# Perceiver block with experts: the end of the kernel shared out anew between VectorE, GpSimd, TensorE and ScalarE

## The chip, the cores and the metric

One Trainium2 chip, one of its cores. The metric is the device time of one execution in microseconds (us), the median of the runs shown. TensorE is PE in the rows, VectorE DVE, ScalarE ACT, GpSimd POOL and SyncE SP; ACTq and SPq are the DMA queues of ScalarE and SyncE, whose issues stand in the trace as rows of their own.

## What is computed

`x` is [32, 64, 512] (2,048 tokens of 512 features) and `ctx_1024` [32, 1601, 512]. Cut to what matters:

```python
x = x + xattn(layernorm(x), ctx_1024)        # cross attention
x = x + recurrence(layernorm(x))             # gated recurrence, 64 steps
x = x + ffn(layernorm(x))                    # 8 experts, 2 for each token
# ffn: top-2 of softmax(x @ gate_w.T); for expert e: y_e = (silu(x @ Wg_e) * (x @ Wu_e)) @ Wd_e
# out[token] = x[token] + w0 * y_first[token] + w1 * y_second[token]
```

All inputs and the output are float32. Only the last line, the sum of a token's own row and its two weighted expert rows, is touched by the change.

## The kernel before

The program runs cross attention, the recurrence and then `experts` (L1956). Tokens are sorted by expert into rows in HBM, and `experts` walks 39 token tiles of 128 rows (`TILES`, the number that suffices for any routing). For each tile PE makes three products of float32r matmuls in three parts (high and low halves of both sides, 12 matmuls of 128 x 512 for each product): `f_G` (gate), `f_U` (up) and `f_Dn` (down), with four transposes into `f_TH` between (`turn_h`). ACT applies Silu to `f_G` and takes the high half `f_hH` of `f_TH`; DVE multiplies, takes the low half `f_hL` (`low_h`) and copies `f_Dn` to `f_yt` (`take_y`), which SP stores as 128 rows of `y_rows` (`routed_y`) in HBM. PE is one step ahead, so that `down(t - 1)` comes behind the two products of tile t. Behind tile 38 come `turn_h(38)` and `down(38)` alone.

**The end.** The tokens themselves stay in SBUF as `x2`, 16 tiles k = 0 to 15 of [128, 512] (`x` in the rows). A token's two expert rows are fetched by indirect DMAs (`gather`, one for a token tile, 128 rows of 2 KB = 256 KB, issued by POOL on its own queue) into `y[i * 16 + k]`, i = 0 for the row with the lower place and i = 1 for the other; these buffers lie in the weights' memory, so the rows call them `w_high` and `w_low`. The first gathers (i = 0) may start when all experts but the last are stored, the second ones (i = 1) when the last expert's rows are. POOL's order is written out by hand (from L2090 on): it runs the gathers of i and its own additions. An own addition is two instructions, a product `y * weight` (L2104) and a sum into `x2` (L2108). POOL adds the first rows of tiles 0 to 8 (`FIRSTS` = 9) and the second rows of tiles 0 to 3 (`POOLS` = 4), and stores tiles 0 to 3 itself, one DMA of 256 KB for a tile (L2119). In round i = 1 it issues gathers 0 and 1, then for each own tile: the next own gather, product, sum, store, and three of the twelve gathers of the others (tiles 4 to 15).

**DVE** does the rest, behind everything else that it has: after `low_h(38)` and `take_y(38)` it waits for `dve_in`, one semaphore on which the 7 first gathers of tiles 9 to 15 and the 12 second gathers of tiles 4 to 15 are all counted, and then runs `second(4)` to `second(15)` (L2365), with `first(9)` to `first(15)` (L2357) among them, 19 instructions `x2 = y * weight + x2`.

**SP and ACT** store tiles 4 to 15 by `store_rows` (L2011), even ones by SP and odd ones by ACT, each tile as four DMAs of 32 rows (64 KB), one for each of the tile's four time steps. Each tile waits for `dve_added`. At the end both wait until their stores have landed.

The lines around it:

```python
for k in range(POOLS, TOKEN_TILES):          # DVE, L2367
    if FIRSTS <= k + 1 < TOKEN_TILES:
        first(k + 1)
    second(k)
```

Of the kernel before, what the change touches and what calls it, by code (L numbers as in the profile page):

```python
# [1955 lines left out]
def experts(nc, sh, ident, ex, rt, out):  # L1956
    D, C, E, F, SLOTS, PARTS = sh.D, sh.C, sh.E, ex.F, ex.SLOTS, ex.PARTS
    TOKEN_TILES, ST = sh.N // P, P // sh.B
    POOLS, FIRSTS, LEAD = 4, 9, 3
    EPS = 1e-9  # L1960
# [3 lines left out]
    with ExitStack() as stack:  # L1964
        def sb(name, shape, dt=F32):
            return stack.enter_context(nc.sbuf_tensor(name, shape, dt))
# [22 lines left out]
        weight = [sb(f"c_weight{i}", [P, TOKEN_TILES]) for i in range(2)]  # L1989
        stored = [sb(f"c_stored{s}", [P, 2], I32) for s in range(2)]  # L1990

        y = [t[:, (E - 1 - i) % SLOTS, part, c].bitcast(F32) for t in (high, ex.low) for i in (2, 1)
             for part in range(PARTS) for c in range(C)][0:2 * TOKEN_TILES]

        G, U, Dn, TX, TH = (psum(n) for n in ("f_G", "f_U", "f_Dn", "f_TX", "f_TH"))

        w_parts, w_high, tile_done = ex.w_parts, ex.w_high, sem("tile_done")
# [6 lines left out]
        place_step, places_made = sem("c_place_step"), sem("c_places_made")  # L2004
        own_in, dve_in = [[sem(f"c_own_in{i}{s}") for s in range(LEAD)] for i in range(2)], sem("c_dve_in")
        weighted, pool_added, first_added, dve_added = sem("c_weighted"), sem("c_pool_added"), sem("c_first_added"), sem("c_dve_added")
# [3 lines left out]

        def store_rows(eng, half):  # L2011
            mine = range(POOLS + half, TOKEN_TILES, 2)
            for k in mine:
                eng.wait_ge(dve_added, k - POOLS + 1)
                for t in range(ST):
                    eng.dma_start(out[:, k * ST + t, :], rt.x2[t * sh.B:(t + 1) * sh.B, k, :]).then_inc(dve_out[half], 16)
            eng.wait_ge(dve_out[half], 16 * ST * len(mine))

# [3 lines left out]
        @block.sync  # L2022
        def _(sp):
            last_row = rt.rows - P

            def load(t, s):
                r = entry(sp, rt.row_i, t, 0, last_row)
                for q in range(QUADS):
                    part = rt.x_rows[bass.ds(r, P), q * P:(q + 1) * P].rearrange("(a j) e -> j a e", a=QUADS)
                    sp.dma_start(xz[s][q * Q:(q + 1) * Q], part).then_inc(x_in[s], 16)  # L2030

            def store(t, s):
                rows = bass.ds(t * P if isinstance(t, int) else sp.snap(t * P), P)
# [12 lines left out]
            body(0, 0, True)
            with sp.Fori(0, TILES // 2 - 1) as i:
                body(2 * i + 1, 1, True)
                body(2 * i + 2, 0, True)
            body(TILES - 2, 1, False)  # L2050
            body(TILES - 1, 0, False)
            store(TILES - 1, 0)
            store_rows(sp, 0)
            for s in range(2):
                sp.wait_ge(y_out[s], 16 * ((TILES + 1 - s) // 2))

        @block.gpsimd
        def _(pool):
# [28 lines left out]
            for i in range(2):  # L2087
# [7 lines left out]
                def gather(k):  # L2095
                    pool.indirect_dma_start(out=y[i * TOKEN_TILES + k], out_offset=None, in_=rt.y_rows,  # L2096
                                            in_offset=bass.IndirectOffsetOnAxis(ap=place[i][:, k:k + 1], axis=0)
                                            ).then_inc(own_in[i][k % LEAD] if k < own else dve_in, 16)

# [11 lines left out]
                for k in range(LEAD - 1):  # L2111
                    gather(k)
                for k in range(own):
                    if k + LEAD - 1 < own:
# [11 lines left out]
        def _(pe):  # L2126
# [48 lines left out]
            down(TILES - 1)  # L2175

        @block.scalar
        def _(act):
# [26 lines left out]
            body(TILES - 2, 1, True)  # L2205
            body(TILES - 1, 0, False)
            take_h(TILES - 1)
            store_rows(act, 1)

        @block.vector  # L2210
        def _(dve):
# [136 lines left out]
            body(TILES - 1, 0, TILES // 2 - 1, None)  # L2348
            low_h(TILES - 1)
            take_y(TILES - 1, 0, TILES // 2)  # L2350

            dve.wait_ge(weights_made, 2)
            dve.wait_ge(dve_in, 16 * (TOKEN_TILES - FIRSTS) + 16 * (TOKEN_TILES - POOLS))

            def first(k):
# [10 lines left out]

            for k in range(POOLS, TOKEN_TILES):  # L2367
                if FIRSTS <= k + 1 < TOKEN_TILES:
                    first(k + 1)
                second(k)  # L2370
# [47 lines left out]
```

## Time and profile before

| | us |
|---|---|
| median of 3 runs | 1279.78 |
| fastest, slowest of them | 1279.63, 1280.62 |
| the profiled execution's own time | 1280.72 |
| its span, first to last instruction | 1279.0 |
| PE busy in the span | 1183.1 (93%) |
| DVE busy | 761.8 (60%) |
| POOL busy | 593.3 (46%) |
| ACT busy | 451.9 (35%) |

The profile page gives the whole span, and in it PE is the busiest engine. The last PE instruction of this program starts at 1259.57 us, 19 us ahead of the end. All that the change touches lies behind 1223 us, where the second gathers begin. So the page's shares say little here, and the trace is to be read by the microsecond, engine by engine, in the last 56 us. Times of rows are us from the span's start.

### The profile page before, as it was taken

What the parts mean: (1) busy time and instruction counts of PE and PEld (TensorE: products, weight loads), DVE (VectorE), ACT (ScalarE), POOL (GpSimd) and SP (SyncE); (2) the same over time, 40 slices, a digit from 0 to 9 for tenths busy, and PEclk for the clock granted to TensorE, in tenths of its full rate; (3) what the DMA queues carried; (4) which work ended last, traced back from release to release, by engine and by line L of the source; (5) the groups of instructions that cost most, each with busy time, mean ns of one, the idle gap of its engine ahead of it and who ended that gap; (6) DMA issues with size and microseconds to landing.
All of it is one profiled execution on the core that took longest, in us unless ns stands there. A gap on an engine that the chain in (4) does not pass through costs nothing. (4 is left out here: it accounts for less than half of the span.)

```text
span 1279.0 us, 29853 instructions
## 1 busy us (share of the span) xinstructions
PE 1183.1 (93%) x10328; PEld 724.2 (57%) x10329; DVE 761.8 (60%) x1548; ACT 451.9 (35%) x1006; POOL 593.3 (46%) x641
## 2 busy tenths in 40 slices
PE   2899999999999999999989789998499999999993
PEld 1344443444443444444457567776388888888882
DVE  5555567555567555577259768888644444444345
ACT  3434455434455434455135335544121121122110
POOL 1123333223333223333039668897198763540972
PEclk9899999999999999999989799999599999999997
DMA  9645765555764545665555557742214444422556
GB/s 330 239 159 197 240 238 170 175 171 198 238 235 168 177 169 203 238 223 168 179 184 149 163 161 228 238 139 95 88 50 164 154 157 162 138 77 71 161 170 190
DMA packets 127155, 225.49 MB, mean 176 GB/s; under 512 B 11976, under 2 KB 68424, under 8 KB 122992
## 3 DMA queue, kind: packets, MB, share of 16 engines
q1 hardware_dynamic: 110880, 181.32, 42.8%
q0 software_dynamic: 10288, 33.57, 7.8%
q10 hardware_dynamic: 5920, 9.72, 2.4%
q8 instruction: 41, 0.67, 0.2%
q14 instruction: 26, 0.21, 0.0%
HBM read 178.95 MB, written 45.61 MB: 176 GB/s over the span
## 5 line engine op out<-in xcount | busy, mean ns | idle before, releaser
L340 POOL TENSOR_TENSOR wb<-wb,w 128x512 f32<-128x512 f32 x120 | 149.4, 1278 | 330.8 <-ACT wb L526 330.8
L410 PE MATMUL S<-ctxT,x 32*64 32x416 f32 (+1 forms) x4096 | 184.6, 509 | 13.2 <-DVE ctxT L666 13.2
L410 PEld LDWEIGHTS S<-ctxT,x 32*64 32x64 f32 x4096 | 109.3, 133 | 89.9 <-issue 43.3
L648 DVE STREAM_TRANSPOSE ctxT<-ctx_one 128x1024 f32<-128x1024 f32 (+1 forms) x128 | 115.2, 947 | 23.1 <-DMA ctx_one<-in_ctx_dram 22.9
L445 PE MATMUL O<-ctx_one,probsT 128*64 128x512 f32 (+1 forms) x448 | 111.3, 612 | 0.0
L540 ACT ACTIVATE x<-S,w2R,w3R 128x128 f32<-128x128 f32 x256 | 93.6, 492 | 19.5 <-PE S L401 19.5
L2063 POOL TENSOR_TENSOR w_low<-w_low,w_high 128x2048 fp32r<-128x2048 f32 x21 | 96.8, 4612 | 1.7
L2234 DVE TENSOR_TENSOR f_hL<-f_TH,f_hH 128x512 fp32r<-128x512 f32 x39 | 27.0, 691 | 117.6 <-ACT f_hH L2188 117.5
L2193 ACT ACTIVATE sg<-f_G 128x512 f32<-128x512 f32 x39 | 23.3, 598 | 202.0 <-PE f_G L2140 202.0
L2138 PE MATMUL f_G<-w_high,f_xH 128*128 x156 | 62.1, 398 | 17.4 <-DVE f_xL L2228 17.0
L526 ACT ACTIVATE wb<-w,hcb 128x512 f32<-128x512 f32 x120 | 77.5, 746 | 0.0
L1522 PE MATMUL Pb<-w_high 128*32 128x128 f32 x2016 | 69.8, 280 | 6.6 <-DVE w_high L1813 6.5
L592 ACT ACTIVATE ctxT<-S,nmx 128x768 f32<-128x768 f32 (+1 forms) x64 | 37.2, 593 | 105.7 <-DVE nmx L679 105.7
L673 DVE TENSOR_REDUCE mx<-S 128x1 f32<-128x832 f32 x16 | 16.4, 1024 | 94.0 <-PE S L410 94.0
L634 DVE BATCH_NORM_STATS2 stats<-x_sb 128x6 f32<-128x512 f32 x16 | 11.1, 692 | 93.7 <-DMA x_sb<-in_x_dram 93.7
L425 PE MATMUL Y<-wb,hcT 128*64 128x512 f32 x256 | 64.7, 605 | 0.0
L2138 PE MATMUL f_U<-w_high,f_xH 128*128 x156 | 64.5, 414 | 0.0
L1522 PEld LDWEIGHTS Pb<-w_high 128*32 128x32 f32 x2016 | 52.3, 111 | 20.9 <-DVE w_high L1813 17.4
L2138 PE MATMUL f_Dn<-w_high,f_hH 128*128 x156 | 60.8, 390 | 1.6 <-DVE f_hL L2234 1.6
L2081 POOL CAST w_high<-w_low 128x2048 fp32r<-128x2048 f32 x21 | 39.9, 1898 | 47.9 <-DVE c_weight L2330 25.7
L417 PE MATMUL Y<-w,f 128*128 128x512 f32 x128 | 61.9, 606 | 0.0
L2140 PE MATMUL f_G<-w_high,f_xL 128*128 x156 | 61.8, 396 | 0.0
(294 smaller groups left out, 2559.2 us busy)
## 6 DMA issues: line engine op xcount, KB each, us to landing
ctx_one<-in_ctx_dram SPq DMA_DIRECT2D x64, 512.0 KB, 4.5
x<-in_ctx_dram SPq DMA_DIRECT2D x16, 1536.0 KB, 9.5
ctx_two<-in_ctx_dram SPq DMA_DIRECT2D x16, 1536.0 KB
ctx_one<-in_ctx_dram SPq DMA_DIRECT2D x64, 256.0 KB, 5.2
w_low<-_L_ffn_gate_up_proj_dram POOLq DMA_DIRECT2D x10, 1024.0 KB, 8.1
f_xz<-routed_x SPq DMA_DIRECT2D x156, 64.0 KB, 1.9
routed_y<-f_yt SPq DMA_DIRECT2D x39, 256.0 KB
routed_y<-zero SPq DMA_DIRECT2D x24, 256.0 KB, 10.4
```

The costliest lines, as they stand in the source:

```text
L340: pool.tensor_tensor(wb[:, slot, b], wb[:, slot, b], w0[:, c], ALU.add).then_inc(wb_ready, 1)
L410: last = pe.matmul(S[64 * b:64 * b + 64, a, 0:tiles * Q], qr[a * Q:(a + 1) * Q, k, 64 * b:64 * b + 64], ctxT[a * Q:(a + 1) * Q, 0:tiles, b ...
L417: last = pe.matmul(Y[:], lhsT[:, c, :], w12[:, w + c, :], start=False, stop=(w > 0 and c == C - 1))
L425: last = pe.matmul(Y[64 * b:64 * b + 64, :], hcT[s][:, c, 64 * b:64 * b + 64], wb[:, c % 2, b, :], start=c == 0, stop=False)
L445: last = pe.matmul(O[64 * b:64 * b + 64, :], probsT[0:rows, n, 64 * b:64 * b + 64], src[0:rows, i, :], start=(n == 0), stop=(n == JT - 1))
L526: act.activation(wb[:, c % 2, b], w3[:, c], ACT.Copy, scale=hcb[:, c, b:b + 1]).then_inc(wb_step, 1)
L540: act.activation(qr[:, k, :], S[:, e, c * P:(c + 1) * P], ACT.Identity, scale=w3R[:, k:k + 1], bias=w2R[:, k:k + 1]).then_inc(q_ready, 1)
L648: return dve.transpose(ctxT[:, pos:pos + n, b], src[:, i:i + n, :].rearrange("p t (k r) -> p t k r", r=Q))
L1522: last = pe.matmul(Pb[o * B:(o + 1) * B, 0:P], src[:, c, prev, :], WrT[:, c, o * P:(o + 1) * P], start=(c == 0), stop=(c == C - 1))
L2063: pool.tensor_tensor(low, low.bitcast(F32), high[:, e % SLOTS, part].bitcast(F32), ALU.subtract).then_inc(w_parts, 1)
L2138: pe.matmul(bank[:], aH[:, c, :], high[:, slot, part, c, :], start=(c == 0), stop=False)
L2140: last = pe.matmul(bank[:], aL[:, c, :], high[:, slot, part, c, :], start=False, stop=(c == C - 1))
```

## The change

Four edits, all in `experts`.

1. **Tiles 4 to 7 are summed by PE** (`TURNS` = 4). ACT makes four diagonal matrices `diag[i]` = identity times the second weights of tile 4 + i, behind its last Silu and ahead of `take_h(38)`. Behind `down(38)` PE computes, for each of the four tiles, `ident x x2[k]` and adds `diag[i] x y[16 + k]` in PSUM, both plain float32 matmuls, into the banks `f_G`, `f_U`, `f_TX` and `f_TH`. ACT copies each sum from PSUM over `x2[k]` and stores the tile, with the same four DMAs as before.
2. **Stores.** `OTHERS` = 8: DVE's seconds are tiles 8 to 15 only. SP stores tiles 8, 10, 12 and 14. ACT stores tiles 4 to 7 and, one after each, tiles 9, 11, 13 and 15.
3. **DVE's first additions** move: tiles 9 to 12 between `low_h(38)` and `take_y(38)` (`BEFORE_LAST` = 4), tiles 13 to 15 right behind it. The semaphore `dve_in` becomes two, `others_in[0]` and `others_in[1]`, so that the first additions wait for first gathers alone.
4. **POOL, round i = 1**: the twelve gathers of the others are issued right behind own gathers 0 and 1, ahead of all own additions.

```diff
@@ experts @@
-    POOLS, FIRSTS, LEAD = 4, 9, 3
+    POOLS, TURNS, FIRSTS, LEAD = 4, 4, 9, 3
+    OTHERS = POOLS + TURNS
+    BEFORE_LAST = 4
...
+        diag = [sb(f"c_diag{i}", [P, P]) for i in range(TURNS)]
+        sums = [G, U, TX, TH]
...
+        def store_rows(eng, k, done):
+            for t in range(ST):
+                eng.dma_start(out[:, k * ST + t, :], rt.x2[t * sh.B:(t + 1) * sh.B, k, :]).then_inc(done, 16)
+
+        def store_added(eng, k):
+            half = (k - OTHERS) % 2
+            eng.wait_ge(dve_added, k - OTHERS + 1)
+            store_rows(eng, k, dve_out[half])
@@ block.gpsimd @@
                 for k in range(LEAD - 1):
                     gather(k)
+                if i:
+                    for other in range(own, TOKEN_TILES):
+                        gather(other)
                 for k in range(own):
...
-                    for other in range(own + k * others // own, own + (k + 1) * others // own):
+                    for other in range(own + k * others // own, own + (k + 1) * others // own) if not i else ():
                         gather(other)
@@ block.tensor, behind down(TILES - 1) @@
+            pe.wait_ge(others_in[1], 16 * (TOKEN_TILES - POOLS))
+            for i in range(TURNS):
+                k = POOLS + i
+                pe.wait_ge(diag_made, i + 1)
+                pe.wait_ge(pool_added, k + 1)
...
+                pe.matmul(sums[i][:], ident[:], rt.x2[:, k, :], start=True, stop=False)
+                pe.matmul(sums[i][:], diag[i][:], y[TOKEN_TILES + k], start=False, stop=True).then_inc(sum_full, 1)
@@ block.scalar @@
             body(TILES - 1, 0, False)
+            act.wait_ge(weights_made, 2)
+            for i in range(TURNS):
+                act.activation(diag[i][:], ident[:], ACT.Copy, scale=weight[1][:, POOLS + i:POOLS + i + 1]).then_inc(diag_made, 1)
             take_h(TILES - 1)
-            store_rows(act, 1)
+            mine = range(OTHERS + 1, TOKEN_TILES, 2)
+            for i in range(TURNS):
+                k = POOLS + i
+                act.wait_ge(sum_full, i + 1)
+                act.copy(rt.x2[:, k, :], sums[i][:]).then_inc(sum_taken, 1)
+                act.wait_ge(sum_taken, i + 1)
+                store_rows(act, k, act_out)
+                if i < len(mine):
+                    store_added(act, mine[i])
@@ block.vector @@
             low_h(TILES - 1)
+            dve.wait_ge(weights_made, 2)
+            dve.wait_ge(others_in[0], 16 * (TOKEN_TILES - FIRSTS))
+            for k in range(FIRSTS, FIRSTS + BEFORE_LAST):
+                first(k)
+            take_y(TILES - 1, 0, TILES // 2)
+            for k in range(FIRSTS + BEFORE_LAST, TOKEN_TILES):
+                first(k)
+            dve.wait_ge(others_in[1], 16 * (TOKEN_TILES - POOLS))
+            for k in range(OTHERS, TOKEN_TILES):
                 second(k)
```

**ACT, from its last Silu on.** In the kernel before (`f_hH` is `take_h` of tiles 37 and 38; the pattern of a waiting DMA and three more comes six times, for tiles 5, 7, 9, 11, 13 and 15):

```order
L2193 ACTIVATE sg<-f_G 128x512 [waits f_h_ready,f_g_full]
L2188 CAST f_hH<-f_TH 128x512 [waits tile_done,f_h_full] x2
L2016 DMA out_dram<-x 32x512 [waits c_dve_added]
L2016 DMA out_dram<-x 32x512 x3
L2016 DMA out_dram<-x 32x512 [waits c_dve_added]
L2016 DMA out_dram<-x 32x512 x3
L2016 DMA out_dram<-x 32x512 [waits c_dve_added]
L2016 DMA out_dram<-x 32x512 x3
```

In the changed kernel (the pattern from the COPY on comes four times, with the sums of tiles 4, 5, 6 and 7 and, behind each, tile 9, 11, 13 or 15):

```order
L2223 ACTIVATE sg<-f_G 128x512 [waits f_h_ready,f_g_full]
L2218 CAST f_hH<-f_TH 128x512 [waits tile_done,f_h_full]
L2239 ACTIVATE c_diag<-ident,c_weight 128x128 [waits c_weights_made]
L2239 ACTIVATE c_diag<-ident,c_weight 128x128 x3
L2218 CAST f_hH<-f_TH 128x512 [waits tile_done,f_h_full]
L2245 COPY x<-f_G 128x512 [waits c_sum_full]
L2020 DMA out_dram<-x 32x512 [waits c_sum_taken]
L2020 DMA out_dram<-x 32x512 x3
L2020 DMA out_dram<-x 32x512 [waits c_dve_added]
L2020 DMA out_dram<-x 32x512 x3
L2245 COPY x<-f_U 128x512 [waits c_sum_full]
L2020 DMA out_dram<-x 32x512 [waits c_sum_taken]
```

ACT's queue held 24 store DMAs and nothing between them; now it holds 32, with a copy ahead of every eight.

**DVE, behind the last tile's `low_h`** (`f_hL`). Before:

```order
L2234 TENSOR_TENSOR f_hL<-f_TH,f_hH 128x512 [waits tile_done,f_hH_ready]
L2248 COPY f_yt<-f_Dn 128x512 [waits f_y_out0,tile_done]
L2365 SCALAR_TENSOR_TENSOR x<-w_high,c_weight,x 128x512 [waits c_pool_added,c_dve_in,c_weights_made]
L2365 SCALAR_TENSOR_TENSOR x<-w_high,c_weight,x 128x512 [waits c_pool_added] x3
L2357 SCALAR_TENSOR_TENSOR x<-w_high,c_weight,x 128x512
L2365 SCALAR_TENSOR_TENSOR x<-w_low,c_weight,x 128x512 [waits c_pool_added]
L2357 SCALAR_TENSOR_TENSOR x<-w_high,c_weight,x 128x512
L2365 SCALAR_TENSOR_TENSOR x<-w_low,c_weight,x 128x512 [waits c_first_added]
```

Now:

```order
L2279 TENSOR_TENSOR f_hL<-f_TH,f_hH 128x512 [waits tile_done,f_hH_ready]
L2396 SCALAR_TENSOR_TENSOR x<-w_high,c_weight,x 128x512 [waits c_others_in0,c_weights_made]
L2396 SCALAR_TENSOR_TENSOR x<-w_high,c_weight,x 128x512 x3
L2293 COPY f_yt<-f_Dn 128x512 [waits f_y_out0,tile_done]
L2396 SCALAR_TENSOR_TENSOR x<-w_high,c_weight,x 128x512 x3
L2404 SCALAR_TENSOR_TENSOR x<-w_low,c_weight,x 128x512 [waits c_pool_added,c_others_in1]
L2404 SCALAR_TENSOR_TENSOR x<-w_low,c_weight,x 128x512 [waits c_first_added] x7
```

Twelve seconds become eight, and the seven firsts stand ahead of all seconds, four of them ahead of the last copy of `f_Dn`.

**POOL, round i = 1.** Before:

```order
L2096 DMA w_high<-routed_y,c_place 128x512 [waits f_y_out1,c_weights_made,f_y_out0,c_counts_made]
L2096 DMA w_high<-routed_y,c_place 128x512 x2
L2104 TENSOR_TENSOR w_high<-w_high,c_weight 128x512 [waits c_own_in10]
L2108 TENSOR_TENSOR x<-x,w_high 128x512 [waits c_pool_added,c_weighted]
L2119 DMA out_dram<-x 4x32x512 [waits c_pool_added]
L2096 DMA w_high<-routed_y,c_place 128x512 x4
L2104 TENSOR_TENSOR w_high<-w_high,c_weight 128x512 [waits c_own_in11]
L2108 TENSOR_TENSOR x<-x,w_high 128x512 [waits c_pool_added,c_weighted]
L2119 DMA out_dram<-x 4x32x512 [waits c_pool_added]
```

Now:

```order
L2107 DMA w_high<-routed_y,c_place 128x512 [waits f_y_out1,c_weights_made,f_y_out0,c_counts_made]
L2107 DMA w_high<-routed_y,c_place 128x512 x5
L2107 DMA w_low<-routed_y,c_place 128x512 x8
L2107 DMA w_high<-routed_y,c_place 128x512
L2115 TENSOR_TENSOR w_high<-w_high,c_weight 128x512 [waits c_own_in10]
L2119 TENSOR_TENSOR x<-x,w_high 128x512 [waits c_pool_added,c_weighted]
L2133 DMA out_dram<-x 4x32x512 [waits c_pool_added]
L2107 DMA w_high<-routed_y,c_place 128x512
```

Twelve gathers have moved from between the additions to their front; the number of POOL's instructions is the same.

## Rows read from the trace of the kernel before

**Rows 1.** Chain that ended last, from 1250 us: start, us, what

```profile
1256.88 5.82 DMA w_low<-routed_y,c_place
1262.79 2.74 DVE x L2365 x4
1265.53 0.66 DVE x L2357
...
1274.80 0.66 DVEq L1964
```

**Rows 2.** Timeline of POOL, round i = 1: start, us, engine, line, op

```profile
1223.65 0.95 POOL L2096 DMA_INDIRECT w_high<-routed_y,c_place  x1 [2.21 <-DMA routed_y<-f_yt]
1224.91 0.96 POOL L2096 DMA_INDIRECT w_high<-routed_y,c_place  x1 [0.30 <-issue]
...
1227.15 1.05 POOL L2104 TENSOR_TENSOR w_high<-w_high,c_weight 128x512 f32<-128x512 f32 x1
1228.27 1.29 POOL L2108 TENSOR_TENSOR x<-x,w_high 128x512 f32<-128x512 f32 x1
1229.86 0.80 POOL L2119 DMA_DIRECT2D out_dram<-x  x1 [0.30 <-POOL x L2108]
...
1256.88 0.96 POOL L2096 DMA_INDIRECT w_low<-routed_y,c_place  x1 [0.30 <-issue]
```

**Rows 3.** Timeline, the last PE, ACT and DVE work of the expert tiles

```profile
1255.43 0.59 ACT L2188 CAST f_hH<-f_TH 128x512 fp32r<-128x512 f32 x1 [5.28 <-PE f_TH L2132]
1256.05 0.69 DVE L2234 TENSOR_TENSOR f_hL<-f_TH,f_hH 128x512 fp32r<-128x512 f32 x1 [0.36 <-ACT f_hH L2188]
1259.57 0.39 PE L2140 MATMUL f_Dn<-w_high,f_hL 128*128 x1
1260.00 0.69 DVE L2248 COPY f_yt<-f_Dn 128x512 f32<-128x512 f32 x1 [3.26 <-PE f_Dn L2140]
```

**Rows 4.** Timeline of ACT's queue, stores: start, us, xcount issues together

```profile
1264.63 3.29 ACTq L2016 DMA_DIRECT2D out_dram<-x  x7
...
1275.50 0.32 ACTq L2016 DMA_DIRECT2D out_dram<-x  x1
...
1275.50 1.75 ACTq L2016 DMA_DIRECT2D out_dram<-x  x4
```

**Rows 5.** Timeline of SP's queue while ACT's queue stood still

```profile
1272.54 0.89 SPq L2016 DMA_DIRECT2D out_dram<-x  x2
```

**Rows 6.** Timeline of PE, plain float32 matmuls of an earlier stage, and one group

```profile
81.40 1.98 PE L417 MATMUL Y<-w,f 128*128 128x512 f32 x4
66.42 3.70 PE L417 MATMUL Y<-w,hqT 128*128 128x512 f32 x8
...
L417 PE MATMUL Y<-w,f 128*128 128x512 f32 x128 | 61.9, 606 | 0.0
```

**Rows 7.** Groups of ACT by form: count, busy us, mean ns, idle before

```profile
L1092 ACT COPY w_high<-g_W 128x512 f32<-128x512 f32 x4 | 2.3, 578 | 0.0
```

**Rows 8.** Timeline of ACT, an instruction that waits for ACT's own last

```profile
741.09 0.20 ACT L1642 ACTIVATE y_nmean<-y_sum 128x1 f32<-128x1 f32 x1
741.32 0.69 ACT L1644 ACTIVATE w_high<-Yb,y_nmean 128x512 f32<-128x512 f32 x1
```

**Rows 9.** Stretches: us, busy of PE, PEld, DVE, ACT, POOL, granted clock, DMA share, GB/s

```profile
1230.00:1240.00 10.00, 10.00 (x50) 8.27 (x49) 3.68 (x5) 1.79 (x4) 8.08 (x9) 1.00 0.68 207
1260.00:1262.00 2.00, 0.00 (x0) 0.00 (x0) 0.69 (x1) 0.00 (x0) 0.00 (x0) 1.00 0.70 276
1264.00:1266.00 2.00, 0.00 (x0) 0.00 (x0) 2.00 (x4) 0.00 (x0) 0.00 (x0) 0.50 0.56 131
```

**Rows 10.** SP's loads of tile 38's input: issue, median landing, and who reads it

```profile
1230.79 2.88 SPq L2030 DMA_DIRECT2D f_xz<-routed_x  x4
...
f_xz<-routed_x SPq DMA_DIRECT2D x40, 64.0 KB, 1.9
...
1241.59 1.11 DVE L2221 STREAM_TRANSPOSE f_TX<-f_xz 128x512 f32<-128x512 f32 x1
```

More of the change, by code:

```diff
@@ L1995, in experts @@
         G, U, Dn, TX, TH = (psum(n) for n in ("f_G", "f_U", "f_Dn", "f_TX", "f_TH"))
+        sums = [G, U, TX, TH]
+        assert TURNS == len(sums) and OTHERS <= FIRSTS
         w_parts, w_high, tile_done = ex.w_parts, ex.w_high, sem("tile_done")
@@ L2004, in experts @@
         place_step, places_made = sem("c_place_step"), sem("c_places_made")
-        own_in, dve_in = [[sem(f"c_own_in{i}{s}") for s in range(LEAD)] for i in range(2)], sem("c_dve_in")
+        own_in, others_in = [[sem(f"c_own_in{i}{s}") for s in range(LEAD)] for i in range(2)], [sem(f"c_others_in{i}") for i in range(2)]
+        diag_made, sum_full, sum_taken, act_out = sem("c_diag_made"), sem("c_sum_full"), sem("c_sum_taken"), sem("c_act_out")
         weighted, pool_added, first_added, dve_added = sem("c_weighted"), sem("c_pool_added"), sem("c_first_added"), sem("c_dve_added")
@@ L2009, in experts @@
         out_tiles = out.rearrange("b (k t) d -> k t b d", t=ST)
[L2011 to L2017, printed above, removed]
+        def store_rows(eng, k, done):
[5 more added lines that the diff above has]
+            store_rows(eng, k, dve_out[half])
         def entry(eng, tab, t, lo, hi):
@@ L2052, in _ @@
             store(TILES - 1, 0)
-            store_rows(sp, 0)
+            mine = range(OTHERS, TOKEN_TILES, 2)
+            for k in mine:
+                store_added(sp, k)
+            sp.wait_ge(dve_out[0], 16 * ST * len(mine))
             for s in range(2):
@@ L2097, in gather @@
                                             in_offset=bass.IndirectOffsetOnAxis(ap=place[i][:, k:k + 1], axis=0)
-                                            ).then_inc(own_in[i][k % LEAD] if k < own else dve_in, 16)
+                                            ).then_inc(own_in[i][k % LEAD] if k < own else others_in[i], 16)
                 def add(k):
@@ L2175, in _ @@
             down(TILES - 1)
+            pe.wait_ge(others_in[1], 16 * (TOKEN_TILES - POOLS))
[3 more added lines that the diff above has]
+                pe.wait_ge(pool_added, k + 1)
+                if i == 0:
+                    pe.wait_ge(sg_ready, TILES)
+                if i == 1:
+                    pe.wait_ge(h_ready, TILES)
+                if i == 2:
+                    pe.wait_ge(xL_ready, TILES)
+                if i == 3:
+                    pe.wait_ge(hL_ready, TILES)
+                pe.matmul(sums[i][:], ident[:], rt.x2[:, k, :], start=True, stop=False)
+                pe.matmul(sums[i][:], diag[i][:], y[TOKEN_TILES + k], start=False, stop=True).then_inc(sum_full, 1)
         @block.scalar
@@ L2206, in _ @@
             body(TILES - 1, 0, False)
+            act.wait_ge(weights_made, 2)
+            for i in range(TURNS):
+                act.activation(diag[i][:], ident[:], ACT.Copy, scale=weight[1][:, POOLS + i:POOLS + i + 1]).then_inc(diag_made, 1)
             take_h(TILES - 1)
-            store_rows(act, 1)
+            mine = range(OTHERS + 1, TOKEN_TILES, 2)
[7 more added lines that the diff above has]
+                    store_added(act, mine[i])
+            for k in mine[TURNS:]:
+                store_added(act, k)
+            act.wait_ge(act_out, 16 * ST * TURNS)
+            act.wait_ge(dve_out[1], 16 * ST * len(mine))
         @block.vector
@@ L2348, in _ @@
             body(TILES - 1, 0, TILES // 2 - 1, None)
[L2349 to L2353, printed above, removed]
             def first(k):
@@ L2365, in second @@
                 dve.scalar_tensor_tensor(x2, y[TOKEN_TILES + k], weight[1][:, k:k + 1], x2, ALU.mult, ALU.add).then_inc(dve_added, 1)
-            for k in range(POOLS, TOKEN_TILES):
-                if FIRSTS <= k + 1 < TOKEN_TILES:
-                    first(k + 1)
+            low_h(TILES - 1)
+            dve.wait_ge(weights_made, 2)
[7 more added lines that the diff above has]
+            for k in range(OTHERS, TOKEN_TILES):
                 second(k)
```

## The prediction

> **What bounds the end now.** The page shows PE busy for 93% of the span, but nothing that the change touches lies on that part, so I read the chain of waits from its last row backwards. It ends with DVE's additions [rows 1]: from 1262.79 us on they stand back to back, one each 0.66 us, 19 of them, and ahead of them is the landing of POOL's last gather, issued at 1256.88 and 5.82 us on its way. Ahead of that the chain runs through POOL's round i = 1, from the gather at 1223.65 to the one at 1256.88 [rows 2]. PE's last matmul starts at 1259.57 [rows 3], so the expert tiles are ready while DVE still waits for the gather: the end is set by POOL, then by DVE. Behind DVE come the last stores. ACT issues its last four from 1275.50 on, in 1.75 us, so up to 1277.25 [rows 4], and the span ends at 1279.0: 1.75 us behind the last issue, for its landing.
>
> One more thing is to be seen in [rows 4]. Seven issues of ACT's queue that nobody held up took 3.29 us, 0.475 us from one to the next. One that comes after a pause takes 0.32, and four together 1.75. SP's queue does the same while ACT's stands still, two in 0.89 us [rows 5]. So the price is the queue's own, not a share of a common one: 24 issues of ACT are 11.4 us of work that today hides beside DVE's 12.7 us.
>
> **The change, part by part**
>
> *POOL.* A gather costs 1.26 us from start to start (0.95 and 0.30), an own addition with its store 1.05 + 1.29 + 0.80 and the gaps [rows 2]. The change issues the same instructions in another order, so POOL ends at about 1257.8 as before. But the last gather of the others is now number 14 from 1223.65: 1223.65 + 13 x 1.26 = 1240.0. With the landing of 5.82 us [rows 1] it is there at 1246, some 14 us ahead of its first reader. The stall at 1262.79 goes.
>
> *DVE.* `low_h(38)` starts at 1256.05 [rows 3], the four first additions follow from 1256.7 and take 4 x 0.66 = 2.65, up to 1259.4. `take_y(38)` starts at 1260.00 because PE's product ends then, so these four cost nothing; their cover is 0.6 us thick, and beyond it they would delay only DVE. Then from 1260.6 three firsts and eight seconds, 11 x 0.66 = 7.3: DVE is done at 1268.0, against 1275.5 before. That is the gain that the change offers, 7.5 us.
>
> *PE.* A plain float32 matmul of 128 x 512 is two PE instructions: the code calls the one of L417 64 times (16 pairs of batch entries, four chunks each), and its group holds 128 rows. Four rows, two calls, took 1.98 us, eight 3.70 [rows 6]. The granted clock is still 1.00 (the 2.4 GHz level) at 1260 to 1262 and falls to 0.50 behind it, after PE has stood idle [rows 9]; now PE goes straight on, so I take the full clock. The first of the sums can start at 1259.57 + 0.23 = 1259.80, is whole at 1261.78, and all four at 1267.2. The waits ahead of them are all met by then (the diagonals are made in the 5.28 us that ACT stands idle ahead of `take_h(38)` [rows 3]).
>
> *ACT.* This is the term that decides. ACT's queue takes its instructions in order, so the 16 DMAs of tiles 4 to 7, the 16 of tiles 9, 11, 13 and 15 and four copies come one behind the other: 32 issues where there were 24. A copy of such a bank by ACT took 578 ns [rows 7]. From one ACT instruction to the next that waits for it there were 0.03 us (741.09 + 0.20 to 741.32) [rows 8]. A run of eight issues behind a wait is 1.75 + 4 x 0.475 = 3.65. One turn is then 3.65 + 0.03 + 0.58 + 0.03 = 4.29. The first copy starts at 1261.78 + 0.04 and its stores at 1262.43. Three turns later, and one more run of eight: 1262.43 + 12.87 + 3.65 = 1278.95. Neither PE (one sum in 1.85 us) nor DVE (tile 9 at 1263.9, tile 15 at 1268.0) holds a turn up; the tightest is tile 9, wanted at 1264.2.
>
> *SP* has 16 stores from 1263.4 on and is done by 1271. It then waits.
>
> **The sum.** Last issue at 1278.95 against 1277.25: +1.7 us. The landing behind it is the same, so the span becomes 1280.7. What was DVE's bound is now ACT's queue: the 7.5 us won on DVE go unused, because the queue needs 16.5 us from its first issue on (eight more issues are 3.8 us, the three copies inside 1.9 us), where 13.0 sufficed before, waits for DVE and all. The profiled execution took 1280.72 us for its span of 1279.0 and lies 0.94 above the median of 1279.78; I add the 1.7 to the median: **1281.5 us**, 0.13% slower. About 0.2%, or 2.6 us, is what a measurement of this kernel can tell from no change.
>
> What the trace does not show is how long ACT takes from its own copy to a DMA that waits for it, and from a DMA's issue to the next copy. The nearest row from below is the 0.03 above; from above it is POOL, whose sum and the store that waits for it have 0.30 between them [rows 2]. I take 0.03, as ACT's own. With 0.30 in all seven places it is 7 x 0.27 = +1.9 us: 1283.4. The issue price has 0.475 at one end and the 0.32 of an issue after a pause at the other; I take 0.475, since a full queue is what we shall have.
>
> [...]
>
> **The rivals**
>
> 1. *The copies cost more than their own time* (slower). Place: ACT's queue, at each COPY, where the queue drains, computes and starts again. For it: POOL's 0.30 us, and that no row shows ACT going between copies and issues in this form. Against it: [rows 8]. Half of the gaps at 0.30 give +1.1, 1282.6; all 1283.4. It decides from 0.12 us more for each of the seven. Chance 0.22.
>
> 2. *Issues become cheap* (faster). If the 0.475 is a price of both queues working, with DMA engines 0.56 busy beside them [rows 9], ACT alone behind 1271 would be quicker. With 0.33 for every issue a turn is 3.3 us, the last issue ends at 1262.43 + 9.9 + 2.6 = 1274.9, and the time is 1277.4. If the issues bound nothing at all, DVE's 1268.0 and a landing of 2 us leave 1271. Against it: SP's pair alone at 0.89 [rows 5]. Chance 0.06. [...]
>
> 3. *DVE and POOL hold each other up* (a little slower). DVE's first additions read two operands from SBUF and now run where POOL ends its last sum, 1256.7. If one waits for the other for up to POOL's 1.29 us [rows 2], tile 9's second comes at 1265.2 at the worst, 1.0 us behind ACT's wish: 1282.5. The trace has no such overlap. Chance 0.04. The Trainium skill (SBUF: State Buffer, the part on the engine ports) has this rule: the pair of ports that both share is locked for a whole instruction.
>
> 4. *The burst of gathers delays PE* (slower; the change does then not only what it says). Fourteen gathers in a row put a gather each 1.26 us where 1230 to 1240 had six and two stores beside them, at a DMA share of 0.68 [rows 9]; two more in ten microseconds make it perhaps 0.85. Tile 38's input is issued at 1230.79 to 1233.67, lands in 1.9 us and is read at 1241.59 [rows 10], so it may come six microseconds late for nothing. Beyond that each microsecond costs one; with 2 us of it the time is 1283.5. Chance 0.03.
>
> **How the numbers follow.** My forecast has 0.65: the last issue between 1278.4 and 1279.8, so 1281.0 to 1282.3, all within 0.2% of before. The range takes in rival 1 up to all gaps at 0.30 and a little for the median's own spread of 1 us, and below only what a median can fall: 1280.2 to 1283.6. Slower by over 0.2% (above 1282.3) holds rivals 1 and 4 and a small part of the forecast's: 0.27. Faster by over 0.2% (below 1277.2) holds the most of rival 2 and whatever I don't see: 0.07. The rest, 0.66, is within 0.2%.
>
> **What would show it.** In the changed profile: DVE's first `x` row at 1256.7, its last second done at 1268; no idle time of DVE in front of `others_in`; eight pairs of a PE row behind 1259.8, the last at 1267; ACT's queue without a pause from 1262.4 to 1279 but for four copies of 0.58; SP's stores done by 1271. The chain that ended last should run through ACT and its queue for its last 16 us. The prediction is wrong if ACT's queue stands waiting for `dve_added` or `sum_full`, if its issues lie closer than 0.45 us, or if PE's last `f_Dn` moves from 1259.6 by more than 0.5 us.

## The result, and the profile after

Over 13 runs of each kernel the changed one took 1282.48 us in the median (1281.41 to 1287.1), the one before 1280.62 (1279.37 to 1283.92). The ratio is 1.0018 with a 95% interval of 1.001 to 1.0025: slower. The interval leaves out 1, and its upper end goes past the 0.2% that the prediction took for the least that can be told from no change. The prediction had 1281.5 us on a median of 1279.78, +0.13%, so within 0.2% of before. The profiled execution has a span of 1280.9 us against 1279.0.

The chain of waits that ended last, from 1240 us on (start, us, what), has changed its owner [rows 1]:

```profile
1260.83 0.87 PE f_G L2205 x2
1261.73 0.59 ACT x L2245
1262.34 0.36 ACTq L2020
...
1274.32 0.45 ACTq L2020
1274.81 0.58 ACT x L2245
```

DVE is no longer in its last 19 us, and the gather's landing is gone. ACT's whole timeline from 1255 us on:

```profile
1255.40 0.58 ACT L2218 CAST f_hH<-f_TH 128x512 fp32r<-128x512 f32 x1 [4.11 <-PE f_TH L2146]
1261.73 0.59 ACT L2245 COPY x<-f_G 128x512 f32<-128x512 f32 x1 [5.74 <-PE f_G L2205]
1262.34 3.74 ACTq L2020 DMA_DIRECT2D out_dram<-x  x8
1266.12 0.58 ACT L2245 COPY x<-f_U 128x512 f32<-128x512 f32 x1 [3.81 <-DVE x L2404]
1266.74 3.66 ACTq L2020 DMA_DIRECT2D out_dram<-x  x8
1270.44 0.58 ACT L2245 COPY x<-f_TX 128x512 f32<-128x512 f32 x1 [3.73 <-issue]
1271.06 3.71 ACTq L2020 DMA_DIRECT2D out_dram<-x  x8
1274.81 0.58 ACT L2245 COPY x<-f_TH 128x512 f32<-128x512 f32 x1 [3.79 <-issue]
1275.43 3.66 ACTq L2020 DMA_DIRECT2D out_dram<-x  x8
```

From 1261.73 on this queue never stands still: four times a copy of 0.58, a gap of 0.03 to 0.04 on each side, eight issues in 3.66 to 3.74. (The idle time in brackets is that of ACT's arithmetic part; the queue's rows fill it.) The last issue ends at 1279.09, where it ended at 1277.25 before [rows 4]. SP's and DVE's rows:

```profile
1263.38 7.54 SPq L2020 DMA_DIRECT2D out_dram<-x  x16
...
1256.63 2.98 DVE L2396 SCALAR_TENSOR_TENSOR x<-w_high,c_weight,x 128x512 f32<-128x512 f32 x4
1260.01 0.69 DVE L2293 COPY f_yt<-f_Dn 128x512 f32<-128x512 f32 x1 [0.41 <-PE f_Dn L2154]
1260.62 2.06 DVE L2396 SCALAR_TENSOR_TENSOR x<-w_high,c_weight,x 128x512 f32<-128x512 f32 x3
1262.61 5.38 DVE L2404 SCALAR_TENSOR_TENSOR x<-w_low,c_weight,x 128x512 f32<-128x512 f32 x8
```

DVE is done at 1268.0 and SP at 1270.9; they then stand idle for 13 and 10 us beside a full queue. PE's last `f_Dn` and its first and last sums (a sum is two float32 calls, and a call two PE instructions):

```profile
1259.58 0.39 PE L2154 MATMUL f_Dn<-w_high,f_hL 128*128 x1
1259.81 1.02 PE L2204 MATMUL f_G<-x,ident 128*128 128x512 f32 x2
1260.67 1.02 PE L2205 MATMUL f_G<-w_high,c_diag 128*128 128x512 f32 x2
...
1265.82 1.02 PE L2205 MATMUL f_TH<-w_high,c_diag 128*128 128x512 f32 x2
```

And what the burst of gathers did, POOL's last gather of the others and the stretch around it (columns as in [rows 9]):

```profile
1240.59 0.96 POOL L2107 DMA_INDIRECT w_low<-routed_y,c_place  x1 [0.30 <-issue]
```

```profile
1230.00:1240.00 10.00, 10.00 (x48) 8.30 (x47) 3.68 (x5) 1.66 (x3) 7.56 (x9) 1.00 0.91 259
```

PE is busy for all of these ten microseconds at full clock with the DMA engines at 0.91, and its last `f_Dn` starts at 1259.58 (before 1259.57 [rows 3]).

### The profile page after: what moved, and what is told of

The parts are those of the page before. It is cut to its first block and busy times, and to the rows that moved or that the text cites. A ratio compares the mean times of both kernels' runs of the same rounds, so it can differ in the third digit from the quotient of the medians.

```text
span 1280.9 us, 29896 instructions
## 1 busy us (share of the span) xinstructions
PE 1189.7 (93%) x10344; PEld 727.6 (57%) x10345; DVE 758.7 (59%) x1544; ACT 454.8 (36%) x1014; POOL 592.9 (46%) x641
## 5 line engine op out<-in xcount | busy, mean ns | idle before, releaser
L648 DVE STREAM_TRANSPOSE ctxT<-ctx_one 128x1024 f32<-128x1024 f32 (+1 forms) x128 | 114.8, 946 | 20.6 <-DMA ctx_one<-in_ctx_dram 20.5
L2152 PE MATMUL f_G<-w_high,f_xH 128*128 x156 | 62.1, 398 | 17.6 <-DVE f_xL L2273 17.4
L673 DVE TENSOR_REDUCE mx<-S 128x1 f32<-128x832 f32 x16 | 16.4, 1025 | 93.3 <-PE S L410 93.3
L519 ACT ACTIVATE tok_rows<-x_sb,nr,rstd 128x512 f32<-128x512 f32 x16 | 13.0, 813 | 137.7 <-POOL nr L333 137.7
```

The costliest lines, as they stand in the source:

```text
L648: return dve.transpose(ctxT[:, pos:pos + n, b], src[:, i:i + n, :].rearrange("p t (k r) -> p t k r", r=Q))
L2152: pe.matmul(bank[:], aH[:, c, :], high[:, slot, part, c, :], start=(c == 0), stop=False)
```

## The experiments

In the profiled executions the expert tiles end at different times, whatever the kernel: DVE's last copy of `f_Dn` starts between 1258.6 and 1261.9 us (at 1263.7 in experiment 12, where the kernel itself delays it). So the tails are compared by the **tail time**, from the start of that copy to the end of the span: 1279.0 - 1260.00 = 19.0 us before, 1280.9 - 1260.01 = 20.9 changed. Ratios are timed, to the kernel before on the same chip, with their 95% interval; the tail is that of one profiled execution, and the change that the two show differs by up to 2.3 us (experiment 6). **Theory Q** is the prediction's: ACT's queue of issues sets the end.

| kernel | tail, us | ratio |
|---|---|---|
| before | 19.0 | 1 |
| changed | 20.9 | 1.0018 (1.001 to 1.0025) |
| changed without PE's sums | 17.1 | 0.9973 (0.9964 to 0.9981) |
| before, gathers in front only | 16.9 | 0.9977 (0.9967 to 0.9986) |
| before, first additions moved only | 17.2 | 0.9991 (0.9981 to 1.0001) |
| changed, stores shared 24 and 24 | 17.3 | 0.9977 (0.9968 to 0.9986) |
| changed, one store DMA for a tile | 38.1 | 1.0131 (1.0116 to 1.0147) |
| changed, a quarter of the bytes | 20.4 | 1.0012 (1.0003 to 1.0022) |
| changed, gathers as before | 24.9 | 1.0049 (1.0036 to 1.0063) |
| no sums, seconds first | 16.4 | 0.9971 (0.996 to 0.9983) |
| the same, a quarter of the bytes | 14.9 | 0.9959 (0.9946 to 0.9972) |
| the same, GpSimd stores two | 18.9 | 0.9996 (0.9987 to 1.0005) |
| the same, GpSimd stores four | 21.5 | 1.0015 (1.0006 to 1.0024) |
| the same, GpSimd adds six tiles | 17.4 | 1.0011 (1.0002 to 1.002) |

**1. PE's part taken out.**

```diff
-    POOLS, TURNS, FIRSTS, LEAD = 4, 4, 9, 3
+    POOLS, TURNS, FIRSTS, LEAD = 4, 0, 9, 3
-        sums = [G, U, TX, TH]
+        sums = []
...
-            pe.wait_ge(others_in[1], 16 * (TOKEN_TILES - POOLS))
-            for i in range(TURNS):
...
```

With `TURNS` at 0 the stores are shared out 24 and 24 again, as before the change. What is left of the change are parts 3 and 4, the first additions and the gathers.

> The changed kernel without its PE part: DVE adds the seconds of tiles 4 to 15 itself and SP and ACT store six tiles each; the other edits stay. Theory Q (ACT's issue queue sets the end, 0.475 us for each store DMA): DVE's twelve seconds run from 1262.6 to 1270.6 and bind nothing; ACT's 24 issues run from 1264.0 to 1275.4, against 1279.1 in the changed kernel and 1277.25 before. So the span is about 1277.2: 3.7 us shorter than the changed kernel's, 1.8 us (0.14%) shorter than before's, ratio to before 0.9986. Theory P (DVE's additions set the end, so PE's four tiles are a gain of four additions): slower than the changed kernel by 2.7 us, ratio to before about 1.004.

The tail is 17.1 us where Q gave 17.2 and P 23.6. ACT's queue:

```profile
1265.46 11.37 ACTq L2020 DMA_DIRECT2D out_dram<-x  x24
```

24 issues without a gap, 0.474 us each, while DVE's last second ends 4.8 us ahead of their end. So PE's sums, which take four additions off DVE, cost the change 3.8 us together with the sharing of stores that comes with them, and parts 3 and 4 alone gain 1.9. The timed ratio shows more than that, 3.4 us; the 1.5 us between the two are not explained. They may lie in what the tail does not hold or in the spread of the runs before (1278.55 to 1284.89).

**2. One edit alone, gathers in front.**

```diff
+                if i:
+                    for other in range(own, TOKEN_TILES):
+                        gather(other)
...
-                    for other in range(own + k * others // own, own + (k + 1) * others // own):
+                    for other in range(own + k * others // own, own + (k + 1) * others // own) if not i else ():
```

> The kernel before with one edit alone, the second gathers in front of GpSimd's additions. Theory Q: DVE's 19 additions start at 1260.65 instead of 1262.79 and end at 1273.3; the stores of the last tile follow, so the span is 2.1 us shorter than before's, about 1276.9, ratio 0.9983. Rival (the burst of gathers delays PE's tiles): PE's last f_Dn starts later than 1259.6 by what it costs, and the gain is gone, ratio 1.000 or above.

```profile
1262.35 13.01 ACTq L2016 DMA_DIRECT2D out_dram<-x  x24
```

16.9, by 2.1 shorter, as Q had it. DVE's 19 additions start right behind its copy, at 1260.91, and still set the end. PE is busy without a pause from 1224 to 1250 us, and its last `f_Dn` starts 0.3 us later than before, at 1259.88, less than what one execution differs from the next.

**3. One edit alone, the first additions.**

```diff
-            take_y(TILES - 1, 0, TILES // 2)
...
+            dve.wait_ge(others_in[0], 16 * (TOKEN_TILES - FIRSTS))
+            for k in range(FIRSTS, FIRSTS + 4):
+                first(k)
+            take_y(TILES - 1, 0, TILES // 2)
+            for k in range(FIRSTS + 4, TOKEN_TILES):
+                first(k)
+            dve.wait_ge(others_in[1], 16 * (TOKEN_TILES - POOLS))
             for k in range(POOLS, TOKEN_TILES):
-                if FIRSTS <= k + 1 < TOKEN_TILES:
-                    first(k + 1)
                 second(k)
```

> The kernel before with one edit alone: DVE's first additions around its last copy of f_Dn, the gathers and everything else as before. Theory Q: the last gather still lands at 1262.7, so DVE's twelve seconds run from 1262.8 to 1270.8 instead of 19 additions to 1275.5; then the queues bind, 24 issues of ACT from 1264.2 to 1275.6, and the span ends at 1277.4, 17.4 us from DVE's last copy of f_Dn, ratio to before 0.9987. Rival (the wait for the gather is the bound, so the order of additions behind it gives nothing beyond four additions): 19.0 less 2.6, the same 16.4 or more only if the queues are not full.

```profile
1263.83 11.33 ACTq L2016 DMA_DIRECT2D out_dram<-x  x24
```

17.2, ACT's 24 issues in 11.33 us: the queues bind and not DVE, whose last second ends 4.7 us ahead of them. The timed ratio alone, 0.9991, can't be told from no change.

The two edits gain 1.8 and 2.1 alone and 1.9 together, and ACT's queue shows why. With the gathers in front alone it starts 2.05 us behind DVE's copy and, with waits for DVE in it, needs 13.01: 15.1. With both edits it needs 11.37 without a wait, but it starts only 4.03 us behind the copy, since the firsts of tiles 13 to 15 now stand ahead of the first second: 15.4. The second edit takes the waits out of the queue and puts as much ahead of it.

**4. The same 48 issues, shared out evenly.**

```diff
+        SP_TILES = [8, 9, 10, 11, 12, 14]
...
-            half = (k - OTHERS) % 2
+            half = 0 if k in SP_TILES else 1
...
-            mine = range(OTHERS, TOKEN_TILES, 2)
+            mine = SP_TILES
...
-            mine = range(OTHERS + 1, TOKEN_TILES, 2)
+            mine = [13, 15]
```

> The changed kernel with the stores shared out 24 and 24: SP stores tiles 8, 9, 10, 11, 12 and 14, ACT its four sums and then 13 and 15. Theory Q: ACT's last issue ends at 1275.2 and SP's at 1274.7, so the span is 3.9 us shorter than the changed kernel's 1280.9, about 1277.0, ratio to before 0.9984. Rival B (the DMA engines are full, the share is 0.86 to 0.91 where both queues work, so bytes set the end): landings grow from 2 us and the gain is below 2 us, ratio 1.000 or above. Rival C (ACT's copies between issues are what costs): the four copies are still there, so the gain is below 1 us.

```profile
1264.08 11.28 SPq L2022 DMA_DIRECT2D out_dram<-x  x24
...
1270.69 5.59 ACTq L2022 DMA_DIRECT2D out_dram<-x  x12
```

17.3 where Q gave 17.0: with PE's sums and ACT's copies all in place, eight issues moved to the idle queue give back 3.6 of the 3.8 us. That sets rival C aside, and B as the main cause.

**5. Bytes or issues.**

```diff
-                eng.dma_start(out[:, k * ST + t, :], rt.x2[t * sh.B:(t + 1) * sh.B, k, :]).then_inc(done, 16)
+                eng.dma_start(out[:, k * ST + t, 0:P], rt.x2[t * sh.B:(t + 1) * sh.B, k, 0:P]).then_inc(done, 16)
```

> The changed kernel with every store DMA of SP and ACT cut to its first 128 of 512 features: the same 48 issues, a quarter of the bytes (three quarters of the output of tiles 4 to 15 are left out). Theory Q (the issue itself costs 0.475 us of ACT's queue): the queue's rows stand as in the changed kernel, from ACT's first store to its last 16.7 us; only the landing may be 0.3 us shorter; 20.6 to 20.9 us from DVE's last copy of f_Dn to the span's end, ratio to before about 1.001. Rival B (the issues are slow because the DMA engines are full): issues at 0.35 us or less, so 4 us and more shorter, ratio to before 0.998 or below.

```profile
1267.22 3.62 ACTq L2020 DMA_DIRECT2D out_dram<-x  x8
...
1271.50 3.62 ACTq L2020 DMA_DIRECT2D out_dram<-x  x8
```

and one stretch of the same run (columns as in [rows 9]):

```profile
1264.00:1268.00 4.00, 3.36 (x8) 1.14 (x6) 4.00 (x7) 0.58 (x1) 0.00 (x0) 1.00 0.32 88
```

The tail is 20.4 us: Q gave 20.6 to 20.9, B at least 4 us less than 20.9. An issue of 16 KB costs the queue nearly what one of 64 KB does, 3.62 to 3.70 for eight against 3.66 to 3.74, though the DMA share fell from 0.89 to 0.32. The price is that of issuing, and bytes have at most 0.5 us of the tail.

Both forms move 32 rows, so this alone does not say whether the price is one for each DMA or one for each row. SP's loads of `f_xz` speak for the DMA: each moves the same 64 KB in 128 pieces of 512 B, and four of them took 1.86 us, 0.465 each, in the changed kernel's trace (2.88 in the one case of [rows 10]):

```profile
1231.31 1.86 SPq L2038 DMA_DIRECT2D f_xz<-routed_x  x4
```

**6. One DMA in place of four.**

```diff
-            for t in range(ST):
-                eng.dma_start(out[:, k * ST + t, :], rt.x2[t * sh.B:(t + 1) * sh.B, k, :]).then_inc(done, 16)
+            eng.dma_start(out_tiles[k], rt.x2[:, k, :]).then_inc(done, 16)
...
```

> The changed kernel with one store DMA of 256 KB for each of the tiles 4 to 15 in place of four of 64 KB: 8 issues for ACT and 4 for SP. Theory Q: neither queue is full any more; DVE is done at 1268.0, PE's last sum at 1266.8, the last issue is at 1268.5. What is left then is bytes: 12 tiles of 256 KB at 260 to 290 GB/s from 1262.3 on are 10.8 to 12.1 us, up to 1273 to 1274.5, and the landing. Span 1274 to 1276, ratio to before 0.996 to 0.998, if a DMA of this form keeps all DMA engines busy; if it uses only some of them, each lands later (6 us as POOL's stores of this form do) and the span is 1275 to 1277. Rival (issue has no part in it): 1280.9 as the changed kernel.

The tail is 38.1 us, and all of these were wrong by far. Two stretches, and ACT's queue in the second:

```profile
1268.00:1272.00 4.00, 0.00 (x0) 0.00 (x0) 0.00 (x0) 0.00 (x0) 0.00 (x0) 0.78 0.25 88
1276.00:1280.00 4.00, 0.00 (x0) 0.00 (x0) 0.00 (x0) 0.22 (x1) 0.00 (x0) 0.50 0.26 102
```

```profile
1275.63 0.59 ACT L2244 COPY x<-f_TH 128x512 f32<-128x512 f32 x1 [8.38 <-issue]
1276.25 9.85 ACTq L2019 DMA_DIRECT2D out_dram<-x  x2
```

The DMA share is 0.25, a quarter of 16 engines, at 88 to 102 GB/s, and ACT's queue stands in an issue for 1.4 us in the median and up to 9.3 us. The destination of this form has 4 as its outermost size, the four time steps. The Trainium skill (DMA: Bandwidth & Descriptors, "Why a DMA increments its semaphore by 16 and not by 1") says that such a DMA runs on the largest number of engines up to 16 that divides the outermost sizes of both sides, here 4: the trace agrees, with its 0.25. I had allowed for fewer engines, but not for issues that take so long. What such an issue waits for no run shows.

**7. The change without its gathers in front.**

```diff
-                if i:
-                    for other in range(own, TOKEN_TILES):
-                        gather(other)
...
-                    for other in range(own + k * others // own, own + (k + 1) * others // own) if not i else ():
+                    for other in range(own + k * others // own, own + (k + 1) * others // own):
```

> The changed kernel with the second gathers where they were before, between GpSimd's additions. Theory Q: others_in is complete at 1262.7 as before, PE's sums start there instead of at 1259.8, ACT's first store 3.0 us later, and the whole of ACT's queue with it: span 1283.9, 23.9 us from DVE's last copy of f_Dn to the end, ratio to before 1.0040. If PE's clock has fallen to 0.50 in the 2.8 us in which PE stands idle, the first sum is late by another 1.9 us: ratio 1.0055. Theory P (ACT's queue is not what counts, so three microseconds of waiting hide beside DVE's work): below 1.002.

24.9, by 4.0 more than the change. The gather landed 3.3 us behind DVE's copy here, and PE's first three rows are

```profile
1262.09 1.12 PE L2201 MATMUL f_G<-x,ident 128*128 128x512 f32 x2 [3.36 <-DMA w_low<-routed_y,c_place]
1263.06 1.54 PE L2202 MATMUL f_G<-w_high,c_diag 128*128 128x512 f32 x2
1264.40 1.91 PE L2201 MATMUL f_U<-x,ident 128*128 128x512 f32 x2
```

where the change had 1.02 for each. The granted clock falls to 0.65 in 1264 to 1268 in this run, toward the lower level of 1.2 GHz, after PE's 3.4 us of waiting. So the first sum is late by another 0.6, not by 1.9. P is out: ACT's first store comes 4.2 us later behind the copy than in the change, and the end 4.0.

**8. Better: the seconds first.** From here on without PE's sums.

```diff
... (PE's part out, as in experiment 1)
-            for k in range(FIRSTS + BEFORE_LAST, TOKEN_TILES):
-                first(k)
             dve.wait_ge(others_in[1], 16 * (TOKEN_TILES - POOLS))
             for k in range(OTHERS, TOKEN_TILES):
+                if FIRSTS + BEFORE_LAST <= k + 1 < TOKEN_TILES:
+                    first(k + 1)
                 second(k)
```

> The kernel without PE's part, and in DVE's order the seconds of tiles 4 to 11 right behind its last copy of f_Dn, the firsts of 13 to 15 among the later seconds. Theory Q: the two queues' 24 issues are then the whole end: they start 2.0 us earlier than in the kernel without PE's part, at 1261.3 by the clock of the profile before, and take 11.4 us, up to 1272.7, and the landing 1.8: span 1274.5, 14.5 us from DVE's last copy of f_Dn to the end (before 19.0, the changed kernel 20.9), ratio to before 0.9965. Rival B (bytes): at 280 GB/s 3.15 MB take 11.2 us as well, so the same or up to 1 us more; if the DMA engines fill up, landings above 3 us show it.

16.4, not 14.5. Of the 1.9 us missing, 0.7 is an error of mine: I let both queues start with tile 4, but ACT's first tile is 5, 2.04 us behind the copy. The rest is in the queue (11.95 for 24 issues, 0.62 the longest of ACT's, 0.80 of SP's) and in the last landing, 2.4 us, while the stretches say

```profile
1264.00:1268.00 4.00, 0.00 (x0) 0.00 (x0) 4.00 (x7) 0.00 (x0) 0.00 (x0) 0.79 0.91 280
1272.00:1276.00 4.00, 0.00 (x0) 0.00 (x0) 0.47 (x1) 0.00 (x0) 0.00 (x0) 0.50 0.93 265
```

**9. Whether that rest is bytes**, the same kernel with the quarter stores of experiment 5.

> The kernel with DVE's seconds first and no PE sums, every store DMA of SP and ACT cut to 128 of 512 features (three quarters of the output of tiles 4 to 15 are left out). That kernel took 16.4 us from DVE's last copy of f_Dn to the end, where 24 issues at 0.475 us from 2.05 us on and a landing of 1.8 would give 15.2. Theory B2 (with two queues full, the DMA engines at a share of 0.9 hold the issues and landings up by the missing 1.1 us): 15.1 to 15.3 us, issues at 0.475. Theory Q alone (the bytes do nothing): 16.4 us as with all bytes.

14.9 us, and ACT's 24 issues take 11.32. That is B2's side, and slightly below its range: with few bytes the end is where the price of issuing alone puts it (15.2 by the sum above), with all of them 1.5 us later. So with both queues full the DMA engines, at a share of 0.9 and 265 to 280 GB/s, add 1.5 us to what the issues cost. The intervals of the two timed ratios overlap; it is the profiles that show this.

**10 and 11. A third queue for the stores.** The kernel of experiment 8, with two and with four tiles stored by GpSimd. The lines are those for two tiles (called e10 in the second of the texts):

```diff
+            for k in range(OTHERS, OTHERS + 2):
+                pool.wait_ge(dve_added, k - OTHERS + 1)
+                pool.dma_start(out_tiles[k], rt.x2[:, k, :]).then_inc(pool_out, 16)
...
-            mine = range(OTHERS, TOKEN_TILES, 2)
+            mine = range(OTHERS + 2, TOKEN_TILES, 2)
...
-            mine = range(OTHERS + 1, TOKEN_TILES, 2)
+            mine = range(OTHERS + 3, TOKEN_TILES, 2)
```

> The kernel with DVE's seconds first and no PE sums; tiles 4 and 5 are stored by GpSimd's own queue, one DMA of 256 KB each, so SP and ACT have 20 issues each. Theory Q: SP's issues run from 2.7 us behind DVE's last copy of f_Dn to 12.3, ACT's from 3.4 to 12.9, and the span ends at 14.9 to 15.3 in place of 16.4; ratio to before 0.9965. Theory B2 (the DMA engines are nearly full either way): at most 0.5 us are gained, 15.9 to 16.4. POOL's two DMAs land 6 to 8 us after their issue, at 10, and bind nothing.

> As e10, with tiles 4 to 7 stored by GpSimd's queue and 16 issues each for SP and ACT. Theory Q: SP's issues run from 4.0 to 11.6 us behind DVE's last copy of f_Dn, ACT's from 4.7 to 12.3; but tile 15's second ends at 10.7 and the end is at 14.2 to 14.5. Theory B2: 3.15 MB at 280 GB/s from 1.4 us on are 12.7 us and the landing, 14.7 to 15.5. If POOL's DMAs are slow to land (8 us each, one behind the other), they end at 4.5 + 8 = 12.5 and bind nothing.

Both theories were wrong: 18.9 and 21.5 us. With four tiles, POOL issues from 1262.61 on. SP's second store then, and a stretch of the same run, are

```profile
1265.38 5.08 SPq L2020 DMA_DIRECT2D out_dram<-x  x1
```

```profile
1268.00:1272.00 4.00, 0.00 (x0) 0.00 (x0) 3.59 (x6) 0.00 (x0) 0.00 (x0) 0.50 0.81 144
```

One issue takes 5.08 us, ACT's longest 4.5 (with two tiles for GpSimd the longest are 2.2 and 3.3 us), and the DMA engines are 0.81 busy for 144 GB/s, half of what they move for the other two queues. From 1260 us on POOL's queue took 31.4% of the engines' time for 1.35 MB in 1350 packets, ACT's 17.9% for 1.05 MB in 768. So POOL's transfers cost the engines more for each byte, and while they are under way the issues of both other queues are long. Why was not tried: POOL's stores are also of the form of experiment 6, 256 KB with an outermost size of 4, which made long issues on ACT's own queue, so the form and not POOL's queue may be the cause.

**12. Six tiles for GpSimd.** Again the kernel of experiment 8, which is "the one before" in the text.

```diff
-    POOLS, TURNS, FIRSTS, LEAD = 4, 0, 9, 3
+    POOLS, TURNS, FIRSTS, LEAD = 6, 0, 9, 3
...
```

> As the one before, and GpSimd takes the seconds of six tiles instead of four and stores them itself. Theory Q: SP and ACT have 20 issues each, 9.5 us from 1261.3, so 1272.6 with the landing, 12.6 us from DVE's last copy of f_Dn to the end, ratio 0.995. POOL ends its last sum at about 1264.5 and its last store lands 6 to 8 us later, 1271 to 1273. Rival L (DVE's additions and POOL's block each other, as both read two operands from SBUF): POOL's products and sums beside DVE's additions take much more than 1.05 and 1.29 us, its last store comes behind DVE's end at 1269, and the span is 1276 or more, ratio 0.9975.

Slower than before, and L is right in the fact and wrong in who waits:

```profile
1257.71 2.24 DVE L2379 SCALAR_TENSOR_TENSOR x<-w_high,c_weight,x 128x512 f32<-128x512 f32 x1
1259.88 1.75 DVE L2379 SCALAR_TENSOR_TENSOR x<-w_high,c_weight,x 128x512 f32<-128x512 f32 x1
1261.55 2.19 DVE L2379 SCALAR_TENSOR_TENSOR x<-w_high,c_weight,x 128x512 f32<-128x512 f32 x1
...
1258.34 1.05 POOL L2115 TENSOR_TENSOR w_high<-w_high,c_weight 128x512 f32<-128x512 f32 x1
1259.47 1.60 POOL L2119 TENSOR_TENSOR x<-x,w_high 128x512 f32<-128x512 f32 x1
...
1262.13 1.05 POOL L2115 TENSOR_TENSOR w_high<-w_high,c_weight 128x512 f32<-128x512 f32 x1
```

POOL's product keeps its 1.05 us and its sum goes from 1.29 to 1.60, but DVE's addition goes from 0.75 to 1.75, 2.19 and 2.24. DVE's copy of `f_Dn`, which is behind four such additions, comes at 1263.66, 7.6 us behind the start of `low_h(38)` where it came 3.95 behind it before: 3.7 us late. The tail of 17.4 us in the table is counted from there, and so leaves these 3.7 us out.

## Why the prediction came out

*The figure.* 1282.48 us is 1.0 above the 1281.5 forecast: inside the range, but just above the 1281.0 to 1282.3 that the forecast kept for itself. The base makes 0.84 of that, since the kernel before has a median of 1280.62 over 13 runs and not the 1279.78 of three. The growth was put at 1.7 us; it is 1.9 by the medians and by the two spans, and 2.3 (1.3 to 3.2) by the timed ratio. The 0.2% that I took for the least that can be told was too coarse: the intervals here reach 0.07 to 0.16% to each side.

*The bound.* The step on which it all rested, that ACT's queue takes the end from DVE, is right: the chain shows it, moving eight issues to SP gives back 3.6 us (experiment 4), and leaving out three quarters of the bytes gives only 0.5 (experiment 5).

*Its size.* One turn was put at 4.29 us and took 4.32 to 4.39. The parts: eight issues 3.65 (3.66 to 3.74), copy 0.58 (0.58 to 0.59), gaps 0.03 (0.03 to 0.04). The last issue was put at 1278.95 and ended at 1279.09; the span at 1280.7, and it was 1280.9.

*PE.* First sum whole at 1261.78, measured 1261.69; last at 1267.2, measured 1266.8. The granted clock was 1.00 throughout, and PE went on without a pause. Experiment 7 shows the other case: 3.4 us of waiting, and it falls.

*DVE.* Done at 1268.0, both. The four first additions ahead of the last copy took 2.98 us. I had 2.65, which is 4 times the step of 0.66 from one start to the next; such a row of four measures 2.73 where POOL has no sum beside it (experiments 3 and 7). They left 0.41 us of the 0.6 that I had as their cover.

*POOL.* It began 0.5 us later, ended its last store's issue at 1258.1, and PE was not delayed, at a DMA share of 0.91 where I had 0.85.

*The rivals.* (1) Costly copies: the gap on both sides of a copy is ACT's own 0.03, not POOL's 0.30. (2) Cheap issues: no, about 0.47 from one to the next with 64 KB as with 16 KB, and ACT's last two runs of eight took 3.71 and 3.66 though SP's queue was done at 1270.9. (3) DVE and POOL in each other's way: it happened, in the 0.25 us by which the four additions were longer beside POOL's last sum (2.98 against 2.73), and it cost nothing. I had its direction half wrong: in experiment 12 DVE waits far more than POOL, and there it costs 3.7 us. (4) The burst: no, PE's last `f_Dn` starts at 1259.58 against 1259.57.

What the prediction did not see is how much stood open next to it: each of four variants (experiments 1, 2, 4 and 8) is 0.2 to 0.3% faster than before where the whole change is 0.2% slower. The kernel with seconds first, without PE's part, is at 0.9971 of before, so 0.47% below the changed one by the two ratios. The kernels at 0.9971 to 0.9977 can't be told apart by their intervals.

## What to carry to other kernels

Before work is moved to an idle engine, count what its queue must issue. ACT looked free at 35% of the span, but in the last 13 us before its last issue its queue had 11.4 us of issuing to do, 24 DMAs that the list of busy engines does not show, and the change gave it eight more. And an edit that takes waits out of a queue gains nothing where it makes the queue start as much later: look at when the first store is ready, not only at when the last addition ends.

## What the runs showed of the hardware that I had not expected

- A store whose outermost size is 4 keeps a quarter of the DMA engines busy (share 0.25, 88 to 102 GB/s), and its issue takes ACT's queue up to 9.3 us.
- While POOL's stores of 256 KB are under way, issues of SP and ACT are long, one of them 5.08 us, and the engines move half of what they do without them (144 GB/s at 0.81 busy against 265 to 280 at 0.9).
- DVE's additions with two operands in SBUF go from 0.75 to as much as 2.24 us beside POOL's products and sums, while POOL's are 1.05 and 1.60. The Trainium skill (SBUF — State Buffer, "SBUF: two separate sides") has whoever comes first hold the pair of ports for a whole instruction while the other waits. The trace agrees that one of the two waits for the other, as each of the three long additions ends 0.56 us behind the end of a POOL instruction. It does not agree on who, as far as the rows of both can be laid side by side: two of them (1257.71 and 1261.55) began 0.6 us ahead of POOL's product (1258.34 and 1262.13), and yet the product took its usual 1.05 and the addition was the one that grew.
